# Second layer of four of the sixteen expert units as three fp32r products, in an eight-core audio encoder block

**Trace summary.** The page is one execution under the profiler, slowest core; times in us unless marked ns, Lnnn a source line. Parts: engine busy times, 40 slices in busy tenths (PEclk is TensorE's granted clock), DMA queues, the critical chain, the costliest instruction groups (busy, mean ns, idle before and its releaser), DMA issues.

```text
span 159.1 us, 2294 instructions; the slowest of 8 cores (155.8 to 159.1 us)
## 1 busy us (share of the span) xinstructions
PE 146.1 (92%) x782; PEld 91.0 (57%) x782; DVE 93.4 (59%) x237; ACT 79.7 (50%) x172; POOL 37.2 (23%) x84
## 2 busy tenths in 40 slices
PE   6669999999699899899896999999999999999991
PEld 1214445658375666668564567787666665666440
DVE  4032669738877979599574335745646844444641
ACT  3113867514665447566457656984576554333000
POOL 7136001671919013324114720001000000000000
PEclk9999999789999999999999599999999999999999
DMA  5999998000000000000000000000000000001001
GB/s 130 210 264 244 262 235 354 32 0 6 4 0 0 0 6 0 1 1 4 2 0 2 4 0 2 4 0 0 0 2 0 0 0 4 0 0 65 0 0 65
DMA packets 2484, 7.57 MB, mean 48 GB/s; under 512 B 437, under 2 KB 1473, under 8 KB 2217
## 3 DMA queue, kind: packets, MB, share of 16 engines
q1 hardware_dynamic: 2185, 6.86, 15.6%
q10 hardware_dynamic: 288, 0.57, 1.5%
HBM read 6.88 MB, written 0.52 MB: 47 GB/s over the span
## 4 chain that ended last, share of the span: by engine, by line
PE 77%; DVE 8%; DMA 7%; issue 3%; ACT 2%; SPq 1%; DVEq 0%
PE ps L1272 17%; PE ps L1047 9%; PE ps L1011 6%; PE ps L1036 6%; PE ps L1013 6%; DMA frames<-in_frames_dram 6%; PE ps L1012 6%; PE ps L1175 3%; PE ps L1091 3%; DVE neg_max L784 3%; PE ps L1255 2%; PE ps L1124 2%; PE ps L1151 1%; PE ps L1199 1%; PE ps L1178 1%
## 5 line engine op out<-in xcount | busy, mean ns | idle before, releaser
L971 DVE TENSOR_TENSOR act_f<-act_f,ps 128x1008 f32<-128x1008 f32 x16 | 19.3, 1203 | 18.6 <-PE ps L1255 16.3
L1272 PE MATMUL ps<-act_f,w 128*128 128x504 f32 x64 | 29.5, 586 | 0.0
L614 ACT ACTIVATE act_f<-ps,ffn_pack 128x504 f32<-128x504 f32 x32 | 20.5, 684 | 15.1 <-PE ps L1013 15.0
L1047 PE MATMUL ps<-frames,conv_in 120*128 120x504 f32 x32 | 18.8, 740 | 2.9 <-DMA frames<-in_frames_dram 2.3
L1036 PE MATMUL ps<-idle 128*128 128x512 bf16 x54 | 15.8, 438 | 2.2 <-DVE idle L657 1.3
L1272 PEld LDWEIGHTS ps<-act_f,w 128*128 128x128 f32 x64 | 11.9, 189 | 9.9 <-issue 8.9
L784 DVE TENSOR_REDUCE neg_max<-ps 126x2 f32<-126x504 f32 (+1 forms) x24 | 15.2, 676 | 3.2 <-PE ps L1127 2.5
L1011 PE MATMUL ps<-xh,w_hi 128*128 128x504 f32 x32 | 16.2, 508 | 0.0
L1047 PEld LDWEIGHTS ps<-frames,conv_in 120*128 120x128 f32 x32 | 7.0, 234 | 14.0 <-DMA frames<-in_frames_dram 7.3
L508 ACT ACTIVATE p<-ps 126x504 f32<-126x504 f32 x24 | 12.7, 584 | 3.1 <-PE ps L1148 2.3
L673 DVE BATCH_NORM_STATS2 bn<-relu_other 128x6 f32<-128x504 f32 x14 | 9.5, 682 | 6.8 <-ACT relu_other L433 6.7
(11 more groups left out here) (221 smaller groups left out, 246.5 us busy)
## 6 DMA issues: line engine op xcount, KB each, us to landing
frames<-in_frames_dram SPq DMA_DIRECT2D x4, 708.8 KB, 15.6
w_raw<-in_we_dram SPq DMA_DIRECT2D x1, 1024.0 KB, 19.0
w<-in_we_dram SPq DMA_DIRECT2D x1, 1024.0 KB, 20.6
pack<-in_pack_dram ACTq DMA_DIRECT2D x1, 493.0 KB, 8.3
frames<-in_frames_dram SPq DMA_DIRECT2D x2, 236.2 KB, 4.8
frames<-in_frames_dram SPq DMA_DIRECT2D x1, 472.5 KB, 9.2
out_dram<-total SPq DMA_DIRECT2D x1, 252.0 KB, 2.1
out_dram<-total SPq DMA_DIRECT2D x2, 126.0 KB, 2.0
```

The costliest lines, as they stand in the source:

```text
L614: act.activation(act_f[p][:, half, :], bank(UP + 2 * (n % 2) + half, D, CH), ACT.Gelu, bias=be1[:, 2 * e + half:2 * e + half + 1]).then_in ...
L971: V.tensor_tensor(act_f[p][:, :, :], act_f[p][:, :, :], share, ALU.mult).then_inc(s_weighed, 1)
L1047: mm(bank(c % 4, D, CH), conv_w, chunk(frames, c), start=True, stop=True).then_inc(s_conv, 1)
L1272: last = mm(bank(DOWN[c], D, CH), w2[:, cols], act_f[n % ACTS][:, half, :], start=False, stop=e == EXPERTS - 1 and half == 1)
```

**Old kernel.**

| | before |
|---|---|
| median of 3 runs | 160.59 us (160.1 to 160.92) |
| the profiled execution | 160.8 us, span of its slowest core 159.1 us |
| spans of the eight cores | 155.8 to 159.1 us |
| granted TensorE clock, mean of a core | 0.978 to 1.000 |
| TensorE busy (PE) | 146.1 us, 92% of the span |
| VectorE busy (DVE) | 93.4 us, 59% |
| ScalarE busy (ACT) | 79.7 us, 50% |
| GpSimd busy (POOL) | 37.2 us, 23% |
| the chain that ended last | PE 77%, DVE 8%, DMA 7%, issue 3%, ACT 2% |

**Computes.**

```python
gate_weights = softmax(relu(xf @ gw1 + gb1) @ gw2 + gb2)
top_w, top_idx = top_k(gate_weights, 2)
top_w = softmax(top_w)
combine = zeros((T, E)).at[arange(T)[:, None], top_idx].add(top_w)
for e in range(8):
    h = gelu(xf @ we1[e] + be1[e], approximate=False)   # 128 -> 256
    y = h @ we2[e] + be2[e]                              # 256 -> 128
    out = out + combine[:, e:e + 1] * y
```

**Patch.** Units 7, 8, 9 and 10 (`SPLIT`) do their `down` as three fp32r products for each half: rounded weights times rounded activations, rounded weights times the activations' rest, and the weights' rest times rounded activations. The second layer's weights are split once, by GpSimd, in eight pieces of a copy and a subtraction each. The weighed activations of the four units are rounded by ScalarE (`round_high`, which follows the gelu three units later) and the rest is taken by VectorE (`rest`). The results lie in rings of three buffers, in memory that the stacks of the attention used; the split weights have new memory. From unit 4 on, the gate weights are spread two units ahead, in step n for unit n + 2, with banks to match; for unit 8 the spread follows `down(6)`. `combine_t(1)` goes ahead of `up(11)`, its eviction and `finish(0)` come a unit earlier. The list of semaphores, with three new ones, is left out of the diff.

```diff
--- before.py
+++ after.py
@@ -43,6 +43,8 @@
 W_PIECES = 8
 UNITS = N_CH * EXPERTS
 ACTS = 8
+SPLIT = range(7, 11)
+RINGS = 3
 WIDE = 256
 GROUPS = ((0, 1), (1, B))
 STATS = ((0, 1), (1, 2), (2, B))
@@ -139,7 +141,11 @@
         total = [sb(f"total{i}", [D, CH]) for i in range(N_CH)]
         x_tok = [sb(f"x_tok{i}", [TILE, 2, 2, HEADS, DQ]) for i in range(2)]
         rope = [sb(f"rope{i}", [TILE, 2, 2, 2, ROT]) for i in range(2)]
-        stack_mem = [sb(f"stack{i}", [128, 8 * T + WIDE - T], F32R) for i in range(3)]
+        with ExitStack() as loop_mem:
+            stack_mem = [sb(f"stack{i}", [128, 8 * T + WIDE - T], F32R, where=loop_mem) for i in range(3)]
+        weighed_hi = [sb(f"weighed_hi{i}", [D, 2, CH], F32R) for i in range(RINGS)]
+        weighed_lo = [sb(f"weighed_lo{i}", [D, 2, CH], F32R) for i in range(RINGS)]
+        sb("stack_end", [128, 32])
         stack = [x[:, 0:8 * T].rearrange("p (s j t) -> p s j t", s=2, j=4) for x in stack_mem]
         neg_max = [sb(f"neg_max{i}", [TILE, 2, 2, 4]) for i in range(2)]
         neg_max_t = [sb(f"neg_max_t{i}", [HEADS, T], F32R) for i in range(2)]
@@ -177,6 +183,8 @@
         o_rec = sb("o_rec", [TILE, 16, 1])
         o_tok = sb("o_tok", [TILE, 2, D])
         o_feat = sb("o_feat", [D, T])
+        w2_hi = sb("w2_hi", [D, EXPERTS * HID], F32R)
+        w2_lo = sb("w2_lo", [D, EXPERTS * HID], F32R)
 
 
         W, F, K = columns(pack, PACK), columns(ffn_pack, FFN_PACK), columns(token_pack, TOKEN_PACK)
@@ -196,7 +204,9 @@
 
         def spread_bank(n):
 
-            return BC + (n % 2 if n > EXPERTS else 0)
+            if n < 5 or n % 2 == 0:
+                return BC
+            return M1 if n < EXPERTS else BC + 1
 
         TR = 0
         Y = (0, 4, 0, 0)
@@ -350,6 +360,17 @@
                 pool.wait_ge(s_wsplit, 2 * k + 1)
                 pool.tensor_tensor(w1_lo[:, cols], w1_raw[:, cols], w1_hi[:, cols].bitcast(F32), ALU.subtract)\
                     .then_inc(s_wsplit, 1)
+
+            def split_second(k):
+
+                if k == 0:
+                    pool.wait_ge(s_raw2, 16)
+                n = EXPERTS * HID // W_PIECES
+                cols = slice(k * n, k * n + n)
+                pool.tensor_copy(w2_hi[:, cols], w2[:, cols]).then_inc(s_split2, 1)
+                pool.wait_ge(s_split2, 2 * k + 1)
+                pool.tensor_tensor(w2_lo[:, cols], w2[:, cols], w2_hi[:, cols].bitcast(F32), ALU.subtract)\
+                    .then_inc(s_split2, 1)
 
             def rotate(b):
 
@@ -414,8 +435,12 @@
             gate_power(0)
             pool.wait_ge(s_chain2, 4)
             causal(B - 1, (0, 1, 2))
-
+            pool.wait_ge(s_router, R_END)
+            for k in range(5):
+                split_second(k)
             gate_power(1)
+            for k in range(5, W_PIECES):
+                split_second(k)
 
         @block.scalar
         def _(act):
@@ -614,6 +639,14 @@
                     act.activation(act_f[p][:, half, :], bank(UP + 2 * (n % 2) + half, D, CH), ACT.Gelu,
                                    bias=be1[:, 2 * e + half:2 * e + half + 1]).then_inc(s_gelu, 1)
 
+            def round_high(n):
+
+                act.wait_ge(s_weighed, n + 1)
+                if n - RINGS in SPLIT:
+                    act.wait_ge(s_down, n - RINGS + 1)
+                act.activation(weighed_hi[n % RINGS][:, :, :], act_f[n % ACTS][:, :, :], ACT.Identity)\
+                    .then_inc(s_round, 1)
+
             gelu(0)
             values_out(z)
             router_tanh(0)
@@ -634,8 +667,10 @@
                 gelu(n)
                 if n == 9:
                     router_tanh(1)
-                if n == 11:
+                if n == 10:
                     combine_out(1)
+                if n - 3 in SPLIT:
+                    round_high(n - 3)
 
         @block.vector
         def _(dve):
@@ -970,6 +1005,12 @@
                 share = bank(spread_bank(n), D, CH).rearrange("p (a b) -> p a b", a=1).to_broadcast([D, 2, CH])
                 V.tensor_tensor(act_f[p][:, :, :], act_f[p][:, :, :], share, ALU.mult).then_inc(s_weighed, 1)
 
+            def rest(n):
+
+                dve.wait_ge(s_round, n - SPLIT[0] + 1)
+                V.tensor_tensor(weighed_lo[n % RINGS][:, :, :], act_f[n % ACTS][:, :, :],
+                                weighed_hi[n % RINGS][:, :, :].bitcast(F32), ALU.subtract).then_inc(s_rest, 1)
+
             def finish(c):
 
                 halves = 1 + c // (N_CH - 1)
@@ -997,8 +1038,12 @@
             weigh(5)
             router(1, range(R_DIFF, R_END))
             for n in range(6, UNITS):
+                if n == EXPERTS:
+                    rest(n - 1)
                 weigh(n)
-                if n == EXPERTS + 2:
+                if n != EXPERTS and n - 1 in SPLIT:
+                    rest(n - 1)
+                if n == EXPERTS + 1:
                     finish(0)
             finish(1)
 
@@ -1251,7 +1296,7 @@
                 pe.wait_ge(s_ct_out, c + 1)
                 if n == 0:
                     pe.wait_ge(s_picked, 1)
-                wait(pe, s_weighed, n - 1 if n > EXPERTS else n)
+                wait(pe, s_weighed, n - 1 if n >= 5 else n)
                 mm(bank(spread_bank(n), D, CH), pick[:, e, :], comb_t[c][:, :], start=True, stop=True).then_inc(s_bc, 1)
 
             def bias(c):
@@ -1265,10 +1310,19 @@
             def down(n):
 
                 c, e = divmod(n, EXPERTS)
-                pe.wait_ge(s_raw2, 16)
-                pe.wait_ge(s_weighed, n + 1)
+                if n in SPLIT:
+                    pe.wait_ge(s_split2, 2 * W_PIECES)
+                    pe.wait_ge(s_rest, n - SPLIT[0] + 1)
+                else:
+                    pe.wait_ge(s_raw2, 16)
+                    pe.wait_ge(s_weighed, n + 1)
                 for half in range(2):
                     cols = slice(e * HID + half * D, e * HID + half * D + D)
+                    if n in SPLIT:
+                        hi, lo = (x[n % RINGS][:, half, :] for x in (weighed_hi, weighed_lo))
+                        last = three(bank(DOWN[c], D, CH), w2_hi[:, cols], w2_lo[:, cols], hi, lo, first=False,
+                                     last=e == EXPERTS - 1 and half == 1)
+                        continue
                     last = mm(bank(DOWN[c], D, CH), w2[:, cols], act_f[n % ACTS][:, half, :], start=False,
                               stop=e == EXPERTS - 1 and half == 1)
                 last.then_inc(s_down, 1)
@@ -1372,15 +1426,19 @@
             down(2)
             logits(1)
             for n in range(3, UNITS):
+                if n == 6:
+                    combine_t(1)
                 if n + 5 < UNITS:
                     up(n + 5)
-                if n == 6:
-                    combine_t(1)
-                if n + 1 < UNITS:
+                if n < 5:
                     spread(n + 1)
+                if n >= 4 and n != EXPERTS - 2 and n + 2 < UNITS:
+                    spread(n + 2)
                 if n == EXPERTS:
                     bias(1)
                 down(n)
+                if n == EXPERTS - 2:
+                    spread(EXPERTS)
 
 
 # ---- launch: eight cores, four batches each; inputs laid out for the loads, the output laid back ----
```

More of the change, by code:

```diff
@@ L231, in build @@
          s_ct, s_ct_out, s_bc, s_up, s_gelu, s_down, s_weighed, s_total, s_out0, s_out1, s_wsplit,
-         s_gsplit, s_picked, s_be2, s_cell, s_blank) = (sem(n) for n in (
+         s_gsplit, s_split2, s_round, s_rest, s_picked, s_be2, s_cell, s_blank) = (sem(n) for n in (
             "s_conv_in s_pack s_token s_masks s_ffn_in s_pick s_raw1 s_raw2 s_pool_c s_idle s_rowsum s_wide s_prepared s_prep s_fold s_fold_hi "
@@ L238, in build @@
             "s_ct s_ct_out s_bc s_up s_gelu s_down s_weighed s_total s_out0 s_out1 s_wsplit "
-            "s_gsplit s_picked s_be2 s_cell s_blank").split())
+            "s_gsplit s_split2 s_round s_rest s_picked s_be2 s_cell s_blank").split())
         s_frames = [sem(f"s_frames{k}") for k in range(len(FRAME_PARTS))]
```

**Forecast.** TensorE was taken as the bound from the first expert unit to the end; 160.59 less 1.3 for the split second layers and 0.3 for the earlier spread gave 159.0 us, range 158.3 to 160.1.

**After the run.** New time over old: 0.9935, so faster.

| | before | after |
|---|---|---|
| median of 17 runs each | 160.92 us | 159.87 us |
| ratio, 95% interval | | 0.9935 (0.9913 to 0.9956) |
| span of the slowest core in the profiled execution | 159.1 us | 159.0 us |
| start of the first weight load of `down(0)` to start of the last additions, all eight cores | 47.19 to 47.22 us | 45.91 to 45.94 us |

The account below looks back on a forecast made before the run.

Parts of the forecast that it names:

- one term: Last unit: gate weights spread a unit earlier remove a 0.3 us wait, the weight load coming at 153.82 instead of 153.50.
- 0.32 us in each, 1.3 us in all: Second layers of four units: six weight loads, 1.37 us, replace four float32 passes, 1.69 us, all on the chain.
- The added work: Split units: weigh, round and rest lie beside the chain, ending 0.5 to 1 us before their down in units 8-10.
- The feared price: Rests on VectorE: 2.9 us each, four units each losing over 1 us, about 163.5 us total; chance of slower 0.07.
- The moved transposes of the gate weights: Reordered combine_t: it should still find the router done about 1 us before.

**Why the prediction was right but for one term.**

**The gain is that of four second layers on a TensorE that never waits.** A change that replaced two float32 products by six fp32r products in four of sixteen units was forecast to save 0.32 us in each, 1.3 us in all. From the first second layer to the last additions the kernel took 47.21 us before and 45.92 us after, 1.29 us less. With two units split instead of four the stretch took 46.57 us, and with none, all reordering kept, 47.23 us and the whole kernel 1.0001 (0.9962 to 1.0039) times the time before. From 105 to 145 us the trace shows TensorE busy throughout, at a granted clock of 1.00, on every core of both kernels. So 0.32 us for each split unit is the whole of it, the difference between four passes 0.42 us apart and six 0.23 us apart.

**The added work was off the path, as forecast.** ScalarE's rounding took 1.04 us (1.2 forecast) and VectorE's subtraction 1.20 us (1.2 forecast); in units 8 to 10 the rests were done 0.4 to 0.8 us before the unit's first product (0.5 to 1 forecast). The feared price, 2.9 us for a rest at the rate of an earlier, much smaller subtraction (0.74 us for 252 columns), did not come: on 1008 columns the same kind of operation cost 1.20 us. That small row was a poor witness. Its fixed part does not explain it: the last additions of the same kernel, also 252 columns but with one operand in PSUM, took 0.42 us. A GpSimd operation ran beside the small subtraction for 0.47 of its 0.74 us, and nothing of GpSimd ran beside the rests; no run removed it, so that it was the cause stays open. The moved transposes of the gate weights found the router done 0.9 us before they began, as forecast (about 1 us). GpSimd did its first five pieces before the first second layer and was free 2.3 us before the second chunk's layer norm needed it; its last piece ended at 116.29 us, 19 us before the first split unit's second layer:

```profile
108.80 0.73 POOL L372 TENSOR_TENSOR w_lo<-w,w_hi 128x256 fp32r<-128x256 f32 x1
111.80 1.02 POOL L401 TENSOR_TENSOR st<-st,half 126x4 f32<-126x4 f32 x1 [2.27 <-DVE st L842]
```

**The term that failed: 0.3 us from the earlier spreads at the end.** The forecast took a weight load of the last unit, which began 0.74 us after the one before it instead of 0.42 us, for a wait of TensorE. It was none. The late load began at 153.82 us, and the pass that it serves began at 153.92, on time behind the one at 153.50, which are these two rows of the kernel before:

```profile
153.50 0.59 PE L1272 MATMUL ps<-act_f,w 128*128 128x504 f32 x1
153.92 0.59 PE L1272 MATMUL ps<-act_f,w 128*128 128x504 f32 x1
```

Where nothing holds it, the load of a float32 pass begins a whole pass ahead (153.08 for the pass at 153.50), and the late one used up 0.32 of these 0.42 us. The eight matmul passes of the last two units stood as one row of 3.55 us, four passes of 0.42 us more than the 1.85 us of a single unit. With the early spread alone the late load was gone and twelve passes stood in one row of 5.23 us, and the stretch was as long as before (47.23 against 47.21 us). The Trainium skill, "TensorE: Matmul & The Clock Gate", section "Step-by-step: what each phase is for", says that TensorE pulls weight loads ahead of matmuls in flight while the matmuls stay in order. The trace agrees: where passes follow each other without a gap, the load comes up to 0.42 us before its pass (153.08 against 153.50 us in the kernel before).

**What the spreads ahead are for.** By themselves they gain nothing, but the split does not pay without them. From a spread to the second layer the path now runs over weigh, rounding and rest, 1.20 + 1.04 + 1.20 us and the steps between engines. With the spreads one unit ahead, and each rest ahead of the next weigh, TensorE had 2.97 us of other work for that time and waited in three of the four units, 0.66, 0.51 and 0.40 us; the stretch took 47.76 us and the kernel 1.0037 (1.0005 to 1.0068) times the time before. The order with the spreads two units ahead is therefore worth 1.84 us to the split kernel and 0 to the unsplit one.

**Size of the whole.** Forecast were 1.6 us less, 159.0 us with a range of 158.3 to 160.1, and measured were 159.87 us; 0.33 us of the distance lie in the start of the sum, 160.59 us from 3 runs, where the 17 runs of the same kernel gave 160.92. The measured ratio 0.9935 (0.9913 to 0.9956) means 1.05 us, 0.7 to 1.4. Without the failed term the forecast would have been 1.3 us, inside that interval. The 0.24 us between 1.29 in the stretch and 1.05 in the whole are within the uncertainty; between the start of the experts' stage and its first second layer nothing changed, since from the last layer norm's transposes to `down(0)` it is 17.3 us in both kernels on every core. What lies ahead of that varies by up to 5 us between cores of the same kernel.

**What to carry to other kernels.**

Where a stage is bound by TensorE without gaps, a float32 product of 504 columns costs two passes of 0.42 us and three fp32r products 3 x 0.23 us: the saving, 0.16 us for a product, is real but small, and it buys a longer chain over ScalarE and VectorE. Issue the input of that chain early enough that it ends before its consumer, or the saving is lost (here 1.3 us gained, 1.8 us lost to waits). To tell whether TensorE waited, look at the rows of matmuls, how much longer a row of eight passes is than one of four, and not at when a weight load began. To measure a change of one stage beside noise from the loads ahead of it, compare the stretch from a fixed instruction to the end on all cores.

**What the runs showed of the hardware.**

- A weight load can start 0.3 us late without delaying its matmul (load at 153.82 us in the kernel before, its pass at 153.92, 0.42 us behind the one at 153.50). After a wait, with the load only 0.03 us ahead of its fp32r product, that product took 0.31 instead of 0.23 us (135.65 to 135.96 us with the spreads one unit ahead).
- Two SBUF operands of 128 x 1008 float32 are subtracted by VectorE in 1.20 us, as fast as with one operand in PSUM (1203 ns for the weigh). An operation on 252 columns took 0.42 us with one operand in PSUM, and 0.74 us with both in SBUF and GpSimd at work beside it.
- On the same instructions the stage repeats to 0.04 us or better on eight cores, while its start differs by 3 to 5 us between the cores of one execution.
